# An edge-gather loop on GpSimd: written out, without copied index lists, with eight groups taken from x

**Profile.** How to read it: one execution, slowest core, us unless ns; L and a number is a source line. 1 busy time by engine, 2 the same in 40 slices (tenths; PEclk the granted TensorE clock), 3 DMA queues, 4 the chain that set the end, 5 groups by cost and what they waited for, 6 DMA issues and landing times. The chain is left out here.

```text
span 2780.2 us, 20646 instructions
## 1 busy us (share of the span) xinstructions
PE 892.3 (32%) x5706; PEld 444.1 (16%) x5706; DVE 1045.5 (38%) x1647; ACT 549.3 (20%) x526; POOL 1741.3 (63%) x1674
## 2 busy tenths in 40 slices
PE   4232222222223222222222222222222220177776
PEld 3010000000001000000000000000000000177662
DVE  3142222223222321222222222222123239899997
ACT  1000000000000000000000000000000019799974
POOL 4746676666666666666666667666676651187763
PEclk8655555555555555555555555555555555599998
DMA  6454444344434443444344434455664349898942
GB/s 199 111 164 94 102 120 117 98 110 125 108 82 119 126 108 90 108 128 117 82 112 123 118 93 107 126 153 145 181 182 117 88 118 385 323 308 297 294 150 94
DMA packets 247377, 404.56 MB, mean 146 GB/s; under 512 B 66782, under 2 KB 132124, under 8 KB 234736
## 3 DMA queue, kind: packets, MB, share of 16 engines
q1 hardware_dynamic: 141417, 290.49, 34.5%
q0 software_dynamic: 50048, 51.30, 10.2%
q10 hardware_dynamic: 55819, 61.63, 6.7%
HBM read 295.52 MB, written 107.76 MB: 145 GB/s over the span
## 5 line engine op out<-in xcount | busy, mean ns | idle before, releaser
L399 POOL DMA_INDIRECT rows<-p_table,idx x1500 | 1418.4, 946 | 738.8 <-issue 460.1
L446 PE MATMUL z_ps<-into_z,with_w 128*64 128x512 f32 (+1 forms) x784 | 381.2, 1071 | 756.3 <-issue 459.4
L551 ACT ACTIVATE z_sb<-z_ps 128x512 f32<-128x512 f32 x196 | 116.7, 596 | 2042.4 <-remote 1237.2
L716 DVE TENSOR_TENSOR z_sb<-z_sb,xg_ps 128x512 f32<-128x512 f32 x144 | 98.5, 684 | 738.7 <-remote 472.5
L493 PE MATMUL xg_ps<-ident,rows 128*128 128x128 f32 x564 | 156.8, 433 | 629.7 <-DMA rows<-p_table,idx 420.5
L685 DVE TENSOR_TENSOR into_z<-d_in,node_ps 84x1024 f32<-84x1024 f32 x196 | 235.3, 1201 | 156.3 <-issue 79.8
L611 DVE COPY idx<-src_idx 128x16 int32 (+1 forms) x93 | 16.9, 183 | 669.0 <-remote 391.4
L1008 POOL TENSOR_TENSOR h_buf<-h_buf,s_all 128x1536 f32<-128x1536 f32 x66 | 223.6, 3434 | 59.2 <-ACT h_buf L979 59.2
L493 PEld LDWEIGHTS xg_ps<-ident,rows 128*128 128x128 f32 x564 | 100.6, 216 | 864.1 <-DMA rows<-p_table,idx 563.2
L446 PEld LDWEIGHTS z_ps<-into_z,with_w 128*64 128x64 f32 x784 | 58.6, 203 | 829.1 <-issue 676.1
L718 DVE BATCH_NORM_STATS2 stats<-z_sb 128x512 f32 (+1 forms) x196 | 135.7, 692 | 65.4 <-DVEq L713 37.2
(11 more groups left out here) (156 smaller groups left out, 738.0 us busy)
## 6 DMA issues: line engine op xcount, KB each, us to landing
s_all<-edge_mem SPq DMA_DIRECT2D x102, 768.0 KB, 7.5
d_in<-dst_f SPq DMA_DIRECT2D x97, 672.0 KB
edge_mem<-z_sb ACTq DMA_DIRECT2D x97, 512.0 KB
into_z<-e_main SPq DMA_DIRECT2D x98, 336.0 KB
near<-near_mem SPq DMA_DIRECT2D x65, 504.0 KB, 4.9
near_mem<-near_one SPq DMA_DIRECT2D x97, 336.0 KB
rows<-p_table,idx POOLq DMA_INDIRECT x1500
agg<-edge_mem SPq DMA_DIRECT2D x8, 768.0 KB
```

The source lines that it names most:

```text
L399: gp.indirect_dma_start(out=to[0:size.tile, t, h, :], out_offset=None, in_=table, in_offset=bass.IndirectOffsetOnAxis(ap=which, axis=0)).t ...
L446: mm = pe.matmul(to[h * F:(h + 1) * F, 0:w], which(h)[0:height], into_z[s][0:height, h, 0:w], start=first, stop=last)
L551: act.activation(z_sb[s][:, 0:size.half], z_ps[s % 2][:, 0:size.half], ACT.Copy).then_inc(e_copied, 1)
L716: v.tensor_tensor(z, z, xg_ps[s][:, part], ALU.add).then_inc(z_copied, 1)
```

**Timings so far.**

| | us |
|---|---|
| runs | 2775.23, 2782.18, 2789.22 (median 2782.18) |
| span of the profiled execution | 2780.2 (its own time is not listed) |
| busy: GpSimd / VectorE / TensorE / ScalarE | 1741.3 / 1045.5 / 892.3 / 549.3 |
| granted TensorE clock, mean over the span | 0.586 |

**Reference program.**

```
total_edge = concatenate([node_feats[src], node_feats[dst], edge_feats])   # 200000 x 169
nbr_filter = sigmoid(bn(total_edge @ W1.T + b1, g1, bt1))
nbr_core   = softplus(bn(nbr_filter, g2, bt2))
agg        = segment_sum(nbr_filter * nbr_core, dst)
out        = layernorm(x + node_feats + bn(agg, g3, bt3))
```

**Modification.** The index copies, their buffers and `idx_ready` go; every gather reads `src_idx`, and GpSimd's loop is written out. GpSimd waits ahead of each group, from group 8 on, for the one turn of group g-4 (`turned`). Eight groups (`X_GROUPS`) are gathered from x in place of four: groups 4 to 7 into `rows_ahead` (moved, and now named `beside`), and the wait for p_table stands ahead of group 8. The turns of the x groups (`turn_x`) and their copies by ScalarE (`copy_x`, eight buffers `xg`) move between the blocks of the projection by `TURN_AFTER_BLOCK`; two stand ahead of z 0 and z 2. Turns 8 to 18 stand ahead of earlier z's by `TURN_BEFORE_Z`; from group 19 on a turn follows its z as before.

```diff
-            idx_pair = [sb(f"idx{s}", [P, 2, 2 * TILES], I32) for s in range(2)]
-            idx = [idx_pair[s // 2][:, s % 2] for s in range(S)]
...
+            X_GROUPS = 2 * S
+            xg = [s_all[:, g // CHUNK, g % CHUNK] for g in range(6)] + [s_all[:, 3, 2], beside[S]]
+            TURN_AFTER_BLOCK = {1: (0,), 2: (1,), 3: (2,), 4: (3,), 6: (4, 5)}
+            TURN_BEFORE_Z = {0: 6, 2: 7, 4: 8, 5: 9, 6: 10, 7: 11, 9: 12, 10: 13, 11: 14, 13: 15, 14: 16, 16: 17, 17: 18}
+            TURNED_BEFORE = 1 + max(TURN_BEFORE_Z.values())
...
-                def gather(j, g, s, size, table):
-
-                    first = isinstance(g, int) and g < 2 * S
-                    if s % 2 == 0 and not first:
-                        gp.wait_ge(idx_ready, j - 3 + (isinstance(j, int) and j == PAIRS_OF - 1))
-                        gp.wait_ge(z_ready, j * 2 - (6 if isinstance(g, int) and g < 3 * S else 2))
-                        gp.sem_inc(bumps, 1)
+                def gather(g, size, table):
+
+                    s = g % S
+                    if g >= 2 * S:
+                        gp.wait_ge(turned, g - (2 * S if g < 3 * S else S) + 1)
                     to, done = (rows_ahead[s], ahead[s]) if is_ahead(g) else (rows[s], gathered[s])
+                    lists = src_idx[:, g, :] if size is FULL else src_idx_r[:]
...
-                for g in range(S):
-                    gather(g // 2, g, g, FULL, x)
+                for g in range(X_GROUPS):
+                    gather(g, FULL, x)
                 gp.wait_ge(p_stored, 16 * BLOCKS)
-                for g in range(S, 3 * S):
-                    gather(g // 2, g, g % S, FULL, p_table)
-                with gp.Fori(3, R_TURN) as i:
-                    for s in range(S):
-                        gather(i * 2 + s // 2, i * S + s, s, FULL, p_table)
-                for g in range(R_TURN * S, GROUPS):
-                    gather(g // 2, g, g % S, FULL, p_table)
-                gather(GROUPS // 2, GROUPS, R_SLOT, RAGGED, p_table)
+                for g in range(X_GROUPS, GROUPS):
+                    gather(g, FULL, p_table)
+                gp.wait_ge(w_in2, (4 + S) * 16)
+                gather(GROUPS, RAGGED, p_table)
...
+                    for g in TURN_AFTER_BLOCK.get(n, ()):
+                        turn_x(g)
...
                         for g in range(GROUPS):
-                            group(g, g % S, g // S, FULL, False)
-                    group(GROUPS, R_SLOT, R_TURN, RAGGED, general)
+                            soon = TURN_BEFORE_Z.get(g)
+                            if soon is not None and soon < X_GROUPS:
+                                turn_x(soon)
+                            elif soon is not None:
+                                turn(soon, soon % S, soon // S, FULL)
+                            z_of(g, g % S, g // S, FULL, False)
+                            if g >= TURNED_BEFORE:
+                                turn(g, g % S, g // S, FULL)
...
+                def copy_x(g):
+                    act.wait_ge(turned, g + 1)
+                    if g == 0:
+                        act.wait_ge(dst_cast, 2)
+                    act.activation(xg[g], xg_ps[g % 3][:], ACT.Copy).then_inc(xg_ready, 1)
...
-                    if s % 2 == 1 and not (isinstance(g, int) and (g < 2 * S or g + S > GROUPS)):
-                        v.wait_ge(z_ready, g + 1)
-                        indices(turn * 2 + s // 2 + 2, s // 2)
                     v.wait_ge(e_copied, g + 1)
```

More of the change, by code:

```diff
@@ L215, in build @@
             more = s_all[:, 4:7].rearrange("p s k w -> p (s k w)")
-            rows_ahead = [more[:, at:at + TILES * 2 * F].rearrange("p (t h f) -> p t h f", t=TILES, h=2)
-                          for at in (n_places, n_places + HALF, 2 * CHUNK * HALF + P, 2 * CHUNK * HALF + P + HALF)]
-            dst_tri = s_all[0:T_P, 6, 0, 0:2 * T_TILES].bitcast(I32)
+            dst_tri = more[0:T_P, n_places:n_places + 2 * T_TILES].bitcast(I32)
+            beside = [more[:, at:at + HALF] for at in range(n_places + 8, n_places + 8 + 5 * HALF, HALF)]
+            rows_ahead = [slot.rearrange("p (t h f) -> p t h f", t=TILES, h=2) for slot in beside[0:S]]
+            X_GROUPS = 2 * S
[3 more added lines that the diff above has]
+            TURNED_BEFORE = 1 + max(TURN_BEFORE_Z.values())
             dst_ri = sb("dst_ri", [2, 1, T_HALF], I32)
@@ L397, in gather @@
                             place = h * size.tiles + t
-                            which = src_idx[:, g, place:place + 1] if first else idx[s][0:size.tile, place:place + 1]
+                            which = lists[:, place:place + 1]
                             gp.indirect_dma_start(out=to[0:size.tile, t, h, :], out_offset=None, in_=table,
@@ L447, in window, with z_of @@
                     return mm
-                def group(g, s, turn, size, general):
+                def z_of(g, s, turns, size, general):
                     w = size.half
                     to = z_ps[s % 2]
-                    alone = not (isinstance(g, int) and g < S)
+                    alone = not (isinstance(g, int) and g < X_GROUPS)
                     after(pe, e_copied, g - 1)
                     if s % 2 == 0:
-                        pe.wait_ge(loaded[s // 2], 16 * turn + 16)
+                        pe.wait_ge(loaded[s // 2], 16 * turns + 16)
                     if not general:
-                        pe.wait_ge(q_low[s], 16 * turn + 16)
-                        pe.wait_ge(q_high[s], 16 * turn + 16)
+                        pe.wait_ge(q_low[s], 16 * turns + 16)
+                        pe.wait_ge(q_high[s], 16 * turns + 16)
                         pe.wait_ge(hot_ready, g + 1)
-                        window(to, s, w, lambda h: with_w[s][:, h, :], P, True, alone).then_inc(e_ready, 1)
+                        window(to, s, w, lambda h: with_w[s][:, h, :], P, True, alone).then_inc(e_ready if alone else win_used, 1)
                     else:
@@ L472, in group @@
                         pe.wait_ge(win_used, (g + 1) * WINDOWS + 1)
[L473 to L487, removed]
-                        pe.wait_ge(xg_ready, g + 1)
[L489 to L493, removed]
@@ L494, in group @@
-                    mm.then_inc(z_ready, 1)
+                        if alone:
+                            pe.sem_inc(e_ready, 1)
+                    if not alone:
+                        pe.wait_ge(xg_ready, g + 1)
+                        pe.matmul(to[:, 0:w], w_rows, xg[g][:, 0:w], start=False, stop=True).then_inc(e_ready, 1)
                 def all_groups(general):
                     if general:
-                        for g in range(2 * S):
-                            group(g, g % S, g // S, FULL, True)
+                        for g in range(X_GROUPS):
+                            if TURN_BEFORE_Z.get(g, X_GROUPS) < X_GROUPS:
+                                turn_x(TURN_BEFORE_Z[g])
+                            z_of(g, g % S, g // S, FULL, True)
@@ L500, in all_groups @@
                         with pe.Fori(2, R_TURN) as i:
                             for s in range(S):
-                                group(i * S + s, s, i, FULL, True)
+                                z_of(i * S + s, s, i, FULL, True)
+                                turn(i * S + s, s, i, FULL)
                         for g in range(R_TURN * S, GROUPS):
-                            group(g, g % S, R_TURN, FULL, True)
+                            z_of(g, g % S, R_TURN, FULL, True)
+                            turn(g, g % S, R_TURN, FULL)
@@ L539, in _ @@
                     act.dma_start(p_view[n], both_out[n][:, :, 1]).then_inc(p_stored, 16)
[L541 to L544, removed]
+                    for g in TURN_AFTER_BLOCK.get(n, ()):
+                        copy_x(g)
                 def copy_z(g, s, turn, size):
-                    act.wait_ge(z_ready if isinstance(g, int) and g < S else e_ready, g + 1)
+                    act.wait_ge(e_ready, g + 1)
                     after(act, z_counted, g - S + 1)
@@ L570, in four @@
                         g = i * S + s
-                        if isinstance(i, int) and i == 0:
-                            copy_rows(g, s, FULL)
+                        if TURN_BEFORE_Z.get(g, X_GROUPS) < X_GROUPS:
+                            copy_x(TURN_BEFORE_Z[g])
                         copy_z(g, s, i, FULL)
```

45 lines of the change are left out of this document (30 added, 15 removed).

**Effect.**

| | before | changed |
|---|---|---|
| median of the runs, us | 2779.94 | 2743.86 (2741.8 to 2747.09) |
| span of the profiled execution | 2780.2 | 2745.2 |
| first gather of g12 (rows 3 before) | 177.86 | 161.08 |
| start of the last gather (rows 2 before) | 2268.5 | 2233.0 |
| GpSimd's stops for TensorE or the copy, us | 254.3 in 44, and 24.5 for TensorE ahead of g12 | 260.3 in 48, with 5.3 ahead of g12 |

What follows compares the result with a forecast made beforehand. GpSimd's gathers were taken as the bound: 1840 us of gathering plus 254.3 us of waits from g12 on. The sum was 2782 - 150 (finer wait) - 20 (start) = 2612 us, range 2500 to 2740 (0.82).

Steps and rivals of the forecast that it cites:

- Part one: GpSimd's steady gathers: without index copies and with a wait per group, the longer stop of each cycle goes; 150 us gained.
- Part two: GpSimd's gather loop written out: branches and registers hide behind the gathers; 0 gained, bounds 0 and 16 us.
- Part three: Start, eight groups gathered from x: g8 starts at about 112, g12 at 158 against 177.86; 20 us gained, bounds 0 and 30.
- E: Rival on GpSimd's stops: they shift, their total stays, the start gains nothing; 2782 us, chance 0.07.
- B: Rival on GpSimd's stops: none remains, one group more of slack suffices; -225, with the start 2537 us, chance 0.13.
- C: Rival on GpSimd's stops: each frees one result, one of 5 us every 4 to 5 groups; 2712 us, chance 0.27.
- D: Rival on GpSimd's stops: it restarts too early, 5 us of waiting per 20 of gathers; slower, 2968 us, chance 0.11.

Runs made afterwards that it cites:

- theory G: Not a run; formed after measuring: a gather has its own pace of about 1.41 us, GpSimd runs 0.16 us a gather ahead, and meanwhile TensorE's results pass one at a time.

**Why the prediction was wrong.**

**The reading of the bound.** "184 x 10.0 = 1840 is gathering", the rest waits, was the step on which everything rested. GpSimd's rows give the issue of a gather, 1.25 us from start to start; the gather's pace is 1.41, and at that pace the 1468 gathers of the 184 groups are 2070 us (the changed kernel took 2233.0 - 161.1 = 2071.9). The waits were no cost beside the gathering but its remainder.

**Part one, 150 us: failed.** "The longer wait of each cycle goes, and the shorter stays": the first stop did move from after six groups to after seven, but it stayed 6 us and the other 5; from g12 on the stops sum to 255.0 where it was 254.3. The slack given by the finer wait lets GpSimd run one group further ahead, and it pays for it at the next stop. The pair's wait put back costs nothing. Whether the copies themselves were worth 0 is open: the run without them and without the loop gained 12.6 us and kept its long gaps, and no run tells the two apart. The reason given for 0, that no gather lasted over 962 ns, is read from the instruction and not from the pace, so the bound of 17 us isn't ruled out.

**Part two: mis-sized.** I took 0 between 0 and 16, and in the changed kernel the whole 16 us of excess are gone; its longest "issue" gap is 0.5 us. But the loop isn't what held them: with the loop written out alone the eight gaps of 1.86 us stayed, and before, one of 1.49 stood at 133.70, among the gathers that were written out already. By the Trainium skill's rule on taken branches (Runtime: NRT & Kernel Launch, Instruction fetch mechanics) they might have gone with the loop; the trace of that run doesn't agree. What else in the change removed them, the part with x, the moved turns or the semaphore increment ahead of each pair that is gone, no run here tells. The steady part gained 2090.7 - 2071.9 = 19 us. Eight gaps, at the 1.3 us by which a cycle with one is longer (92.4 and 91.1), are an estimated 10 of them; why a cycle without one went from 91.1 to 90.6 us stays open.

**Part three, 20 us: right.** g8 started at 116.1 (112 forecast), g12 at 161.1 (158), 17 us gained. The mechanism was as told: the projection crawled under the gathers and ran on at 3 us a block behind them. Only the release came at 97.3, not 91, because GpSimd was 10 us ahead, and three blocks were left to run then, not 2.5. Turn 8 ran at 137.1 (134 forecast) and let GpSimd go on 24 us later; 21 were taken from one row:

```profile
137.09 0.60 PE L447 MATMUL xg_ps<-ident,rows 128*128 128x128 f32 x4
...
161.08 0.94 POOL L400 DMA_INDIRECT rows<-p_table,src_idx  x1 [5.33 <-remote]
```

By theory G the hold has its end from the pace, (161.08 - 116.12) / 32 = 1.405 us a gather, so that the 21 us came near it was in part luck.

**The rivals.** E, "stops shift, their total stays", had the mechanism of the steady part and 0.07; its 2782 lacked the 17 us of the start and the 19 of the steady part. It deserved most of the chance: the two rows that say so, the first copy at 51.63 and the 64 gathers in 91.1 us, were both read and not divided. B rested on the issue alone; C and D had stops decide by what they let through, and no run shows that.

**What to carry to other kernels.**

Divide a long stretch by the count of the suspected instruction before believing its row: an engine that issues DMAs can look busy for 1.25 us a piece, wait in other places for the rest, and still be paced at 1.41 by what it issues. If waits move from one place to another and their sum stays, they are the remainder of a pace; a test is to give the waiting engine idle work and see whether the time changes. Then only fewer of the paced operations help, as half the gathers did.

**What was not expected of the hardware.**

Gathers of 128, 64 and 16 rows, and of 64 and 32 features, all come out at 1.40 to 1.41 us, while the instruction's own row goes from 944 to 837 ns. While gathers go at that pace or GpSimd is ahead of it, results of TensorE, and of GpSimd itself, reach their waiters late; the copies of ScalarE keep their 596 ns. What in the chip has this pace, and why results wait behind it, no run here shows.
